# First projections of two attentions moved into the layer ahead, and semaphores cleared one layer later

## Chip, cores and metric

The program runs on the 8 cores of one Trainium2 chip, the same instructions on each, with its own share of the tokens and no exchange between cores. The time is device microseconds of the slowest core; a run's time is somewhat longer than the span from the first to the last instruction of that core. The engines are TensorE (PE; PEld is its loading of weights), VectorE (DVE), ScalarE (ACT), GpSimd (POOL) and SyncE (SP), which issues DMAs and clears semaphores.

## What is computed

Two macaron blocks on x (2 x 1024 tokens of 256 features); `norm` is a LayerNorm without weights.

```
x = x + 0.5 * moe(norm(x))               # 8 experts, top 2, and one shared
x = x + softmax_attention(norm(x))       # 16 query heads, 4 key heads, rotary, biases
x = x + 0.5 * moe(norm(x))
x = x + 0.5 * ternary_ffn(norm(x))       # SwiGLU with ternary weights
x = x + squared_attention(norm(x))       # q, k through gamma, beta and a LayerNorm per head
x = x + 0.5 * ternary_ffn(norm(x))
```

## The kernel before

Each core computes the layers in front of the last attention for all 1024 tokens of its batch, and the rest for its own 256. The tokens stand in 8 tiles of 128; a chunk is 4 tiles (512 tokens, `CH`), and there are two. Each layer is one or more `Block`s: in a block every engine has a program of its own, written out by hand, with waits on semaphores; at a block's end every engine arrives at a barrier and is released from it. The scheduling is by hand: `Beside` holds steps of other layers (weight preparation, the next layer's normalization) that an engine runs behind a numbered step of a layer's loop.

`program` runs six layers, each inside `k.layer()`. Semaphores that a layer makes are entered in `self.used`; when the layer is done, `layer` opens one more block (line 106) in which SyncE clears them (line 111), so each layer ends with two barriers.

The output of a layer is normalized for the next one by a `Norm`. For the first chunk (`n = 0`) that is done beside the layer's own last steps, and the transposed result (`XT`, chunk 0) is there before the layer ends. The second chunk's sums come last: VectorE adds them into X and takes statistics at the layer's end, and `norm.stats`, `norm.rstd` (GpSimd), `norm.normalize`, `norm.turn` (transposes on TensorE, line 452) and `norm.high` (ScalarE, line 457) stand at the start of the next layer.

`softmax_attention` starts (line 1305) with `project(0)` and `project(1)` on TensorE (line 1316): keys and the first queries of chunk 0, fp32, 128 x 512, two matmuls each, into PSUM banks 0 and 1. ScalarE copies them with their bias (`high`, line 1447), VectorE takes the remainder (`low`, line 1508), and `stack(t)` (line 1331) spreads them over partitions; ScalarE empties the even stacks, VectorE the odd ones (line 1303). `project(2)` needs the second chunk; from it VectorE forms the difference of the two key chunks (line 1572), and the rest of the attention follows from there.

`feature_project` starts the squared attention (line 1899): for each chunk it projects four blocks `m` of queries and keys (line 1920; for chunk 0 in the order 2, 3, 0, 1, with the second chunk's transposes ahead of 0), squares them on ScalarE (line 1967), sums groups (line 1929), takes a square root (line 1969) and scales.

In `experts`, TensorE's loop over `STEPS + LEAD + LAG` steps ends with the down projections (line 635); in `ternary_ffn` with the down projections (line 917) and the sums of squares (line 906).

## Time and profile before

| | us |
|---|---|
| three runs, median | 656.02 (655.05 to 656.48) |
| the profiled execution: its time | 657.37 |
| its slowest core (6): span | 654.5 |
| spans of the eight cores | 647.2 to 654.5 |
| TensorE busy, core 6 | 538.2 (82%) |
| VectorE busy | 442.6 (68%) |
| ScalarE busy | 370.2 (57%) |
| GpSimd busy | 194.9 (30%) |

All stretches are counted from the span's start. A busy share is a mean over six layers with different limits; what a piece of work is worth at a layer's boundary is read there, from the order of events on each engine. A matmul of fp32 operands shows as two entries.

### The profile page before, as it was taken

The numbers are of one execution on the slowest core, as the hardware profiler recorded it, in microseconds if no ns is written. First come the engines' busy times: TensorE is split into PE (matmuls) and PEld (weight loads), VectorE is DVE, ScalarE is ACT, GpSimd is POOL, SyncE is SP. The second block draws the span as 40 slices with busy tenths as digits, with TensorE's granted clock in tenths as the row PEclk, the third lists the DMA queues.
The fourth block names the chain that finished last, engine by engine and source line by source line (L and its number), as shares of the span: only waits on it lengthen the run. The fifth ranks groups of instructions, "written<-read, shape, count | busy, mean of one in ns | idle before, by whom it ended". The sixth has DMA issues, their size and how long they took to land. (4 is left out here: it accounts for less than half of the span.)

```text
span 654.5 us, 9520 instructions; the slowest of 8 cores (647.2 to 654.5 us)
## 1 busy us (share of the span) xinstructions
PE 538.2 (82%) x3310; PEld 248.3 (38%) x3310; DVE 442.6 (68%) x931; ACT 370.2 (57%) x567; POOL 194.9 (30%) x207
## 2 busy tenths in 40 slices
PE   0588879878989999999986669989689859799956
PEld 0334445532322222222232335556445435433435
DVE  3579997767769889989922357998865754362234
ACT  0656552336568888888877144544356525477624
POOL 1106774340014532132233001575035543000003
PEclk9699999789979999999999679999989989899979
DMA  8490000000000000000000000000000000000000
GB/s 233 130 271 2 1 1 2 0 25 11 9 2 10 1 1 1 2 1 1 2 1 0 1 1 2 1 2 1 1 1 0 1 3 0 0 17 1 2 1 17
DMA packets 8275, 12.36 MB, mean 19 GB/s; under 512 B 3700, under 2 KB 6324, under 8 KB 7972
## 3 DMA queue, kind: packets, MB, share of 16 engines
q1 hardware_dynamic: 7700, 11.24, 6.0%
q10 hardware_dynamic: 528, 0.52, 0.3%
q8 instruction: 26, 0.43, 0.3%
q14 instruction: 21, 0.17, 0.1%
HBM read 11.43 MB, written 0.26 MB: 18 GB/s over the span
## 5 line engine op out<-in xcount | busy, mean ns | idle before, releaser
L1499 ACT ACTIVATE pt<-banks 128x1024 f32<-128x1024 f32 x128 | 124.1, 1027 | 6.3 <-PE banks L1376 6.1
L1528 DVE TENSOR_REDUCE maxima<-banks 128x1 f32<-128x512 f32 x156 | 100.0, 682 | 11.4 <-PE banks L1363 11.1
L613 PE MATMUL banks<-x_high,w 128*128 128x512 f16 x208 | 80.8, 389 | 5.1 <-DVE moe_s L698 5.1
L613 PE MATMUL banks<-x_low,w 128*128 128x512 f16 x208 | 80.5, 387 | 0.0
L1389 PE MATMUL banks<-pt,v_aug 128*32 128x512 f32 x512 | 69.9, 618 | 9.8 <-POOL pt L1636 7.7
L1363 PE MATMUL banks<-k_stack,q_stack 48*128 48x512 f16 x206 | 65.9, 391 | 5.6 <-DVE o L1558 1.4
L635 PE MATMUL banks<-w,moe_h_halves 128*128 128x256 bf16 x416 | 56.5, 281 | 15.3 <-DVE moe_h_halves L703 12.7
L1376 PE MATMUL banks<-q_stack,k_stack 58*128 58x512 f16 x256 | 64.5, 389 | 0.7 <-ACT pt L1499 0.6
L680 ACT ACTIVATE moe_s<-banks 128x512 f32<-128x512 f32 x52 | 30.7, 595 | 45.8 <-PE banks L613 45.8
L1636 POOL TENSOR_TENSOR pt<-pt,mask_factor 128x512 f32<-128x512 f32 x32 | 40.5, 1266 | 47.9 <-ACT pt L1499 47.9
L635 PEld LDWEIGHTS banks<-w,moe_h_halves 128*128 128x128 f16 x416 | 40.1, 101 | 35.5 <-DVE moe_h_halves L703 21.2
L703 DVE TENSOR_TENSOR moe_h_halves<-moe_h,moe_h_halves 128x512 f16<-128x512 f32 x52 | 50.9, 978 | 1.4 <-ACT moe_h_halves L669 0.8
L669 ACT ACTIVATE moe_h_halves<-moe_h 128x512 f16<-128x512 f32 x52 | 32.6, 627 | 31.5 <-DVE moe_h L711 28.7
L698 DVE SCALAR_TENSOR_TENSOR moe_s<-banks,moe_scale,moe_s 128x512 f32<-128x512 f32 x52 | 38.5, 744 | 11.9 <-PE banks L613 7.8
L1458 ACT ACTIVATE positive_difference<-banks 128x512 f32<-128x512 f32 x50 | 29.1, 596 | 30.0 <-PE banks L1363 29.9
L1363 PEld LDWEIGHTS banks<-k_stack,q_stack 48*128 48x128 f16 x206 | 16.9, 94 | 66.6 <-DVE maxima L1525 23.1
L896 PE MATMUL banks<-x_high,wq_ternary 128*128 128x512 f16 (+1 forms) x96 | 34.7, 370 | 6.5 <-PEq L106 5.2
L1525 DVE CUSTOM_DVE_ANT_0 positive_difference<-banks,positive_difference 128x512 f32<-128x512 f32 x50 | 33.7, 684 | 9.2 <-PE banks L1363 8.5
L711 DVE TENSOR_TENSOR moe_h<-banks,moe_s 128x512 f32<-128x512 f32 x52 | 35.5, 682 | 3.0 <-PE banks L623 2.6
L2163 ACT ACTIVATE pt<-banks 128x512 f32<-128x512 f32 x48 | 28.3, 598 | 12.0 <-PE banks L2122 11.0
L896 PE MATMUL banks<-x_low,wq_ternary 128*128 128x512 f16 (+1 forms) x96 | 34.6, 369 | 0.0
L1619 POOL TENSOR_SCALAR max_scaled<-row_maxima 128x8 f32<-128x8 f32 x16 | 3.7, 234 | 97.9 <-DVE row_maxima L1536 97.5
(324 smaller groups left out, 962.2 us busy)
## 6 DMA issues: line engine op xcount, KB each, us to landing
w<-in_w SPq DMA_DIRECT2D x3, 832.0 KB, 9.5
w_gate_up<-in_w_gate_up SPq DMA_DIRECT2D x1, 2048.0 KB, 11.2
q_stack<-max_rows SPq DMA_DIRECT2D x128, 0.5 KB
w_proj<-in_w_proj SPq DMA_DIRECT2D x1, 1024.0 KB, 14.6
x<-in_x SPq DMA_DIRECT2D x1, 512.0 KB, 8.0
x<-in_x ACTq DMA_DIRECT2D x1, 512.0 KB, 8.5
wqk<-in_wqk SPq DMA_DIRECT2D x1, 512.0 KB, 11.4
copies<-in_copies SPq DMA_DIRECT2D x1, 512.0 KB, 6.6
```

The source lines that it names most:

```text
L613: mm = pe.matmul(PS[:, bank, :], w[:, d, cols], src[:, d, n * CH:(n + 1) * CH], start=(d == 0 and q == 0), stop=(d == 1 and q == 1))
L635: mm = pe.matmul(Y[:, j, :], HP[:, b, part, j * P:(j + 1) * P], W["w2"][:, c, :], start=(c == 0 and part == 0 and j % 2 == 0), stop=(c == ...
L698: dve.scalar_tensor_tensor(out=S[:, b, :], in0=PS[:, 2 + s % 2, :], scalar=hs.scale[:, c:c + 1], in1=S[:, b, :], op0=ALU.mult, op1=ALU.mul ...
L703: dve.tensor_tensor(HP[:, s % 2, 1, :], H[:, s % 2, :], HP[:, s % 2, 0, :], ALU.subtract).then_inc(halves_ready, 1)
L711: dve.tensor_tensor(H[:, s % 2, :], PS[:, 4, :], S[:, s % RING, :], ALU.mult).then_inc(h_ready, 1)
L896: mm = pe.matmul(PS[:, bank, 0:CH], GU[:, d, cols_at(off + c * P, P)], src[:, d, n * CH:(n + 1) * CH], start=(d == 0 and q == 0), stop=(d ...
L1363: pe.matmul(take("max", a), QS[rows, p, j * P:(j + 1) * P], keys, start=True, stop=True).then_inc(a_ready, 1)
L1376: pe.matmul(PS[:, g, :], KS[rows, unit, st * P:(st + 1) * P], QS[rows, p, :], start=True, stop=True).then_inc(score_ready, 1)
L1389: mm = pe.matmul(PO[32 * g:32 * g + 32, :], VA[:, ev % NKV, st, :], PT[:, r % 2, g, :], start=(st == 0), stop=True, skip_group_check=True)
L1499: act.activation(PT[:, r % 2, heads, :], PS[:, heads, :], ACT.Exp).then_inc(exp_done, 1)
L1528: dve.tensor_reduce(M[:, p, cols_at(TPC * e + j, 1), half], PS[:, RING["max", a][0], :], X_AX, ALU.max).then_inc(max_done, 1)
L1636: pool.tensor_tensor(probs, probs, factor[:, :].unsqueeze(1).broadcast_to([P, GRP, P]), ALU.mult).then_inc(masked, 1)
```

## The change

Three edits. The clear block at each layer's end goes: semaphores are kept (`held`) through the next layer, and SyncE clears them at that layer's start (`clear_retired`). The last layer's are no longer cleared by the program. TensorE's program of the first MoE layer ends with `project(0)` and `project(1)` of the softmax attention, that of the first ternary layer with the projections of blocks 2 and 3 of the squared attention. In the softmax attention the four key stacks, and the work that feeds and empties them, are written ahead of the second chunk's normalization.

```
     def layer(self):
         outer, self.stack, self.used = self.stack, ExitStack(), []
+        semaphores, self.semaphores = self.semaphores, ExitStack()
         with self.stack:
             yield
-            with self.nc.Block() as block:
-                @block.sync
-                def _(sp):
-                    for numbers in runs(handle.num for handle in self.used):
-                        sp.sem_clear(numbers)
-        self.stack = outer
+        assert not self.retired
+        self.held.close()
+        self.held, self.retired, self.used = self.semaphores, self.used, []
+        self.stack, self.semaphores = outer, semaphores
+
+    def clear_retired(self, sp):
+        for numbers in runs(handle.num for handle in self.retired):
+            sp.sem_clear(numbers)
+        self.retired = []
...
# experts, ternary_ffn, softmax_attention, feature_project: first on SyncE
+                k.clear_retired(sp)
...
# experts, end of TensorE's program
+                if squared is not None:
+                    pe.wait_ge(silu_ready, STEPS)
+                    beside.run("pe", STEPS + LEAD + LAG, pe)
...
# ternary_ffn, end of TensorE's program
+                beside.run("pe", STEPS + LAG, pe)
...
# RopeWeights
+    def project(self, pe, XT, n, m, bank):
+        for d in range(KD):
+            mm = pe.matmul(bank, self.WT[:, d, m * P:(m + 1) * P], XT[:, d, cols_at(n * CH, CH)], start=(d == 0), stop=(d == 1))
+        mm.then_inc(self.projected, 1)
...
# softmax_attention, TensorE
-                pe.wait_ge(rope.ready, 4)
-                project(0)
-                project(1)
+                for t in range(TPC):
+                    stack(t)
                 for d in range(KD):
                     norm.turn(pe, NCH - 1, d)
-                for t in range(EARLY_STACKS):
+                for t in range(TPC, EARLY_STACKS):
                     stack(t)
...
# softmax_attention, ScalarE
                 act.activation(DIF[:, :], PS[:, PROJECT_BANKS[0], :], ACT.Copy).then_inc(keys_copied, 1)
+                for t in range(0, TPC, 2):
+                    empty(t)
                 for d in range(KD):
                     norm.high(act, NCH - 1, d)
-                for t in range(0, EARLY_STACKS, 2):
+                for t in range(TPC, EARLY_STACKS, 2):
                     empty(t)
...
# softmax_attention, VectorE
                 norm.stats(dve, NCH - 1)
+                low(0)
                 norm.normalize(dve, NCH - 1)
                 dve.memset(M[:, :, :, :], -3e38).then_inc(maxima_set, 1)
-                low(0)
                 low(1)
...
# FeatureWeights
+    def project(self, pe, XT, m, tokens, bank):
+        for d in range(KD):
+            mm = pe.matmul(bank, self.WT[:, d, m, :], XT[:, d, tokens], start=(d == 0), stop=(d == 1))
+        mm.then_inc(self.y_psum, 1)
...
# feature_project, TensorE
-                        for d in range(KD):
-                            mm = pe.matmul(PS[:, m, 0:w], WT[:, d, m, :], XT[:, d, n * CH:n * CH + w],
-                                           start=(d == 0), stop=(d == 1))
-                        mm.then_inc(y_psum, 1)
+                        if n or m in blocks[2:]:
+                            weights.project(pe, XT, m, cols_at(n * CH, w), PS[:, m, 0:w])
...
# program
+                last = NCH * JC + LEAD + 2
+                beside.add("pe", last, lambda pe: for_softmax.wait(pe, 0))
+                beside.add("pe", last, lambda pe: pe.wait_ge(rope.ready, 4))
+                for i in range(2):
+                    beside.add("pe", last, lambda pe, i=i: rope.project(pe, XT, *PROJECT_ORDER[i], PS[:, PROJECT_BANKS[i], :]))
...
+        beside.add("pe", NCH * FC + 2, lambda pe: for_squared.wait(pe, 0))
+        for m in (2, 3):
+            beside.add("pe", NCH * FC + 2, lambda pe, m=m: feature_weights.project(pe, XT, m, slice(0, CH), PS[:, m, :]))
```

TensorE's program at the boundary between the first MoE layer and the softmax attention, with the semaphores that a row waits for; a branch stands at each block's edge (the second one behind the barrier). Before:

```order
L635 MATMUL banks<-w_15,moe_h_halves 128x256 [waits halves_ready_249]
L635 MATMUL banks<-w_15,moe_h_halves 128x256 x7
L589 UNCONDITIONAL_BRANCH
L1307 UNCONDITIONAL_BRANCH [waits barrier_Pool_Activation_PE_DVE_SP_release]
L1316 MATMUL banks<-x_turned,wqk_t 128x512 [waits rope_weights_ready_158]
L1316 MATMUL banks<-x_turned,wqk_t 128x512 x3
L452 MATMUL banks<-identf,ln_softmax_xn 128x128 [waits ln_softmax_hi_ready_75,ln_softmax_xn_ready_73]
L452 MATMUL banks<-identf,ln_softmax_xn 128x128 x3
L452 MATMUL banks<-identf,ln_softmax_xn 128x128 [waits ln_softmax_hi_ready_75,ln_softmax_xn_ready_73]
L452 MATMUL banks<-identf,ln_softmax_xn 128x128 x3
L1331 MATMUL banks<-qk_parts,stacks 128x512 [waits low_part_287]
L1331 MATMUL banks<-qk_parts,stacks 128x512
```

The same place in the changed program:

```order
L641 MATMUL banks<-w_15,moe_h_halves 128x256 [waits halves_ready_251]
L641 MATMUL banks<-w_15,moe_h_halves 128x256 x7
L1202 MATMUL banks<-x_turned,wqk_t 128x512 [waits rope_weights_ready_158,ln_softmax_hi_ready_75,silu_ready_247]
L1202 MATMUL banks<-x_turned,wqk_t 128x512 x3
L594 UNCONDITIONAL_BRANCH
L1329 UNCONDITIONAL_BRANCH [waits barrier_Pool_Activation_PE_DVE_SP_release]
L1350 MATMUL banks<-qk_parts,stacks 128x512 [waits low_part_288]
L1350 MATMUL banks<-qk_parts,stacks 128x512
```

The four projections stand ahead of the barrier, and the key stacks (eight matmuls; the first two are shown) ahead of the second chunk's transposes.

VectorE's program behind that barrier, from the last small statistic of the second chunk to the key difference. Before:

```order
L423 SCALAR_TENSOR_TENSOR ln_softmax_w_66<-ln_softmax_w_64,ln_softmax_w_65 128x4 [waits ln_softmax_step_70]
L438 TENSOR_SCALAR ln_softmax_xn<-x,ln_softmax_w_61,ln_softmax_w_67 128x256 [waits ln_softmax_xt_ready_74,ln_softmax_rstd_ready_72]
L438 TENSOR_SCALAR ln_softmax_xn<-x,ln_softmax_w_61,ln_softmax_w_67 128x256 x3
L1565 MEMSET maxima 128x256
L1508 SCALAR_TENSOR_TENSOR qk_parts<-banks,bqk_t,qk_parts 128x512 [waits high_part_286] x2
L1303 CAST k_stack<-banks 128x512 [waits stack_in_psum_288] x2
L1303 CAST q_stack<-banks 128x512 [waits stack_in_psum_288] x2
L1572 SCALAR_TENSOR_TENSOR k_difference<-banks,k_difference 128x512 [waits first_keys_copied_298,projected_285]
```

In the changed program:

```order
L428 SCALAR_TENSOR_TENSOR ln_softmax_w_66<-ln_softmax_w_64,ln_softmax_w_65 128x4 [waits ln_softmax_step_70]
L1528 SCALAR_TENSOR_TENSOR qk_parts<-banks,bqk_t,qk_parts 128x512 [waits high_part_287]
L443 TENSOR_SCALAR ln_softmax_xn<-x,ln_softmax_w_61,ln_softmax_w_67 128x256 [waits ln_softmax_xt_ready_74,ln_softmax_rstd_ready_72]
L443 TENSOR_SCALAR ln_softmax_xn<-x,ln_softmax_w_61,ln_softmax_w_67 128x256 x3
L1586 MEMSET maxima 128x256
L1528 SCALAR_TENSOR_TENSOR qk_parts<-banks,bqk_t,qk_parts 128x512 [waits high_part_287]
L1325 CAST k_stack<-banks 128x512 [waits stack_in_psum_289] x2
L1325 CAST q_stack<-banks 128x512 [waits stack_in_psum_289] x2
L1592 SCALAR_TENSOR_TENSOR k_difference<-banks,k_difference 128x512 [waits first_keys_copied_299,projected_159]
```

The first low part moved ahead of the normalization; the rest keeps its order.

TensorE's program at the boundary between the first ternary layer and the squared attention, without waits. Before:

```order
L906 MATMUL banks<-ones,ff_ss 128x1 x4
L872 UNCONDITIONAL_BRANCH
L1909 UNCONDITIONAL_BRANCH
L1920 MATMUL banks<-x_turned,wqk_t 128x512 x4
L452 MATMUL banks<-identf,ln_squared_xn 128x128 x8
L1920 MATMUL banks<-x_turned,wqk_t 128x256 x4
L1929 MATMUL banks<-y_sq,group_sum 32x512 x2
```

In the changed program:

```order
L921 MATMUL banks<-ones,ff_ss 128x1 x4
L1846 MATMUL banks<-x_turned,wqk_t 128x512 x4
L881 UNCONDITIONAL_BRANCH
L1940 UNCONDITIONAL_BRANCH
L457 MATMUL banks<-identf,ln_squared_xn 128x128 x8
L1846 MATMUL banks<-x_turned,wqk_t 128x256 x4
L1958 MATMUL banks<-y_sq,group_sum 32x512 x2
```

The four 512-wide matmuls moved ahead of the barrier; nothing else changed its place.

## Rows read from the trace of the kernel before

**Rows 1.** List of cores: span and mean granted clock.

```profile
core 6: 654.5 us, clock 0.939
```

**Rows 2.** Block ends by line: VectorE's releases, count, ns, first and last start (us).

```profile
L589 DVEq EVENT_SEMAPHORE  x2: 21/21/21, 137.5 to 475.4; - x2
...
L1751 DVEq EVENT_SEMAPHORE  x2: 21/21/21, 379.8 to 634.5; - x2
...
L872 DVEq EVENT_SEMAPHORE  x2: 21/21/21, 534.0 to 654.1; - x2
...
L106 DVEq EVENT_SEMAPHORE  x2: 21/21/21, 380.5 to 475.8; - x2
...
L106 DVEq EVENT_SEMAPHORE  x2: 21/21/21, 634.8 to 654.5; - x2
```

**Rows 3.** Timeline of core 6, first boundary: start, us, engine, line, tiles, idle before.

```profile
132.35 2.18 PE L635 MATMUL banks<-w,moe_h_halves 128*128 128x256 bf16 x16 [0.38 <-DVE moe_h_halves L703]
...
135.89 1.41 DVE L159 BATCH_NORM_STATS2 token_stats<-x 128x6 f32<-128x256 f32 x4
...
137.97 0.17 DVE L415 TENSOR_TENSOR ln_softmax_w<-token_stats 128x4 f32<-128x4 f32 x1 [0.67 <-PEq L106]
137.97 5.34 PE L1316 MATMUL banks<-x_turned,wqk_t 128*128 128x512 f32 x8 [3.44 <-PEq L106]
...
140.00 1.38 DVE L438 TENSOR_SCALAR ln_softmax_xn<-x,ln_softmax_w,ln_softmax_w 128x256 f32<-128x256 f32 x4 [1.17 <-POOL ln_softmax_w L428]
...
141.70 0.69 ACT L1447 ACTIVATE qk_parts<-banks,bqk_t 128x512 f16<-128x512 f32 x1 [9.00 <-PE banks L1316]
...
142.42 0.75 DVE L1508 SCALAR_TENSOR_TENSOR qk_parts<-banks,bqk_t,qk_parts 128x512 f16<-128x512 f32 x1 [0.77 <-ACT qk_parts L1447]
...
143.15 1.04 PE L452 MATMUL banks<-identf,ln_softmax_xn 128*128 128x128 f32 x8
...
144.02 1.89 PE L1331 MATMUL banks<-qk_parts,stacks 128*128 128x512 f16 x8
...
145.09 0.69 DVE L1303 CAST k_stack<-banks 128x512 f16<-128x512 f32 x1 [0.26 <-PE banks L1331]
...
147.85 1.88 PE L1316 MATMUL banks<-x_turned,wqk_t 128*128 128x512 f32 x4
...
149.77 0.69 DVE L1572 SCALAR_TENSOR_TENSOR k_difference<-banks,k_difference 128x512 f32<-128x512 f32 x1 [1.02 <-PE banks L1316]
```

**Rows 4.** Timeline of core 5, TensorE, the same projections.

```profile
134.85 3.67 PE L1316 MATMUL banks<-x_turned,wqk_t 128*128 128x512 f32 x8 [3.44 <-PEq L106]
```

**Rows 5.** Windows of core 6: busy PE, PEld, DVE, ACT, POOL; granted clock; DMA.

```profile
136.00:137.00 1.00, 0.00 (x0) 0.00 (x0) 1.00 (x4) 0.00 (x0) 0.00 (x0) 1.00 0.00 0
...
138.00:139.00 1.00, 1.00 (x2) 0.48 (x3) 0.76 (x7) 0.00 (x0) 0.09 (x1) 0.50 0.17 34
...
532.00:533.00 1.00, 0.00 (x0) 0.00 (x0) 0.96 (x3) 0.00 (x0) 0.00 (x0) 1.00 0.00 0
```

**Rows 6.** Timeline of core 6, boundary ahead of the squared attention.

```profile
528.32 1.02 PE L906 MATMUL banks<-ones,ff_ss 128*128 128x1 f32 x8
...
534.54 6.73 PE L1920 MATMUL banks<-x_turned,wqk_t 128*128 128x512 f32 x8 [5.20 <-PEq L106]
...
536.52 1.38 DVE L438 TENSOR_SCALAR ln_squared_xn<-x,ln_squared_w,ln_squared_w 128x256 f32<-128x256 f32 x4 [1.12 <-POOL ln_squared_w L428]
...
541.98 1.89 PE L1920 MATMUL banks<-x_turned,wqk_t 128*128 128x256 f32 x8
...
543.80 2.77 PE L1929 MATMUL banks<-y_sq,group_sum 128*32 128x512 f32 x8
...
545.03 1.28 ACT L1969 ACT_TABLE_LOAD   x1
...
546.61 0.68 ACT L1969 ACTIVATE deviation<-banks,eps 32x512 f32<-32x512 f32 x1 [0.30 <-PE banks L1929]
...
554.10 5.40 PE L1920 MATMUL banks<-x_turned,wqk_t 128*128 128x512 f32 x8
```

More of the change, by code:

```diff
@@ L86, in __init__ @@
         self.stack = ExitStack()
-        self.used = []
+        self.used, self.retired = [], []
+        self.held, self.semaphores = ExitStack(), ExitStack()
         self.n = 0
@@ L95, in sem @@
         self.n += 1
-        handle = self.stack.enter_context(self.nc.semaphore(f"{name}_{self.n}"))
+        handle = self.semaphores.enter_context(self.nc.semaphore(f"{name}_{self.n}"))
         self.used.append(handle)
@@ L872, in ternary_ffn, with _ @@
         with nc.Block() as block:
+            if out is None:
+                @block.sync
+                def _(sp):
+                    k.clear_retired(sp)
             if out is not None:
@@ L876, in _ @@
                 def _(sp):
+                    k.clear_retired(sp)
                     xv = out.rearrange("(i p) d -> p i d", p=P)
@@ L1083, in __init__ @@
         self.ready = k.sem("rope_weights_ready")
+        self.projected = k.sem("projected")
     def zero(self, pool):
@@ L1225, in softmax_attention @@
     RING = ring_places()
-    WT, BT = rope.WT, rope.BT
+    BT = rope.BT
     Wv, bv, PK = L["wv"], L["bv"], L["stacks"]
@@ L1249, in softmax_attention @@
         factor = k.sb(ctx, "mask_factor", [P, P], F32)
-        projected = k.sem("projected")
+        projected = rope.projected
         high_ready = k.sem("high_part")
@@ L1314, in project @@
                         pe.wait_ge(subtracted, 1)
[L1315 to L1318 removed]
+                    rope.project(pe, XT, n, m, PS[:, PROJECT_BANKS[i], :])
                 def stack(t):
@@ L1657, in _ @@
             def _(sp):
+                k.clear_retired(sp)
                 sp.dma_start(bo[:, :], dram["bo"]).then_inc(bias_loaded, 16)
@@ L1876, in feature_project @@
             "wv1", "group_sum", "group_spread", "eps", "copies", "seen"))
-        WT, BT = weights.WT, weights.BT
+        BT = weights.BT
         q_zeroed = k.sem("q_zeroed")
@@ L1884, in feature_project @@
         RS = spare[0:GR, 0:2 * CH].rearrange("p (a n) -> p a n", a=2)
-        y_psum = k.sem("y_psum")
+        y_psum = weights.y_psum
         y_ready = k.sem("y_ready")
@@ L1899, in feature_project, with _ @@
         with nc.Block() as block:
+            @block.sync
+            def _(sp):
+                k.clear_retired(sp)
             @block.gpsimd
@@ L1918, in _ @@
                         w = width(m)
-                        for d in range(KD):
-                            mm = pe.matmul(PS[:, m, 0:w], WT[:, d, m, :], XT[:, d, n * CH:n * CH + w],
-                                           start=(d == 0), stop=(d == 1))
-                        mm.then_inc(y_psum, 1)
+                        if n or m in blocks[2:]:
+                            weights.project(pe, XT, m, cols_at(n * CH, w), PS[:, m, 0:w])
                     if n:
```

3 lines of the change are left out of this document (1 added, 2 removed).

## The prediction

> **What bounds the kernel now.** I read the list of cores first: one program runs on eight cores and the time is that of the slowest, here core 6 with a span of 654.5 us [rows 1]. Its execution took 657.37 us, so 2.87 us lie around the span; the runs shown have a median of 656.02, 1.35 below this execution, and I carry a difference worked out on this trace over to that median unchanged.
>
> The program is a row of six layers, each ending where the last of five engines arrives. So I then read the releases of the semaphores at the layers' ends [rows 2]. At each end there are two releases: that of the layer's own last block, and, behind it, that of the block that clears semaphores. The reader should see that nothing is computed between the two.
>
> Third, the timeline across the first boundary that the change touches [rows 3]. TensorE ends its last down projection at 132.35 + 2.18 = 134.53 and does nothing until 137.97, while VectorE adds sums and takes statistics until 135.89 + 1.41 = 137.30. Then the two first projections hold TensorE for 5.34 us, ScalarE's first bias copy can begin only at 141.70, and the transposes of the second half, whose input VectorE had finished at 140.00 + 1.38 = 141.38, begin only at 143.15. VectorE's key difference, on which all that follows hangs, is at 149.77. The same projections took 3.67 us on core 5 [rows 4]. The windows say why core 6 was slower: the granted clock is 1.00 through the idle stretch and 0.50 when work resumes [rows 5].
>
> Last, the boundary in front of the squared attention [rows 6]: TensorE ends at 528.32 + 1.02 = 529.34, waits until 534.54, and then takes 6.73 us for two projections, nearly all at half clock.
>
> **The change, part by part.**
>
> *Semaphores cleared in the next layer.* SP's clears move ahead of its DMAs or into a block that is otherwise empty on SP; five clear blocks between layers and one at the end go. At four of the six ends nothing else changes. There the gaps between the two releases are 379.8 to 380.5, 475.4 to 475.8, 634.5 to 634.8 and 654.1 to 654.5 [rows 2]: 0.7 + 0.4 + 0.3 + 0.4 = **1.8 us**. What hides the clears is that no engine waits for SP early in a layer; uncovered, they would cost those 1.8 again. Bounds: 0.9 if half comes back as a colder or longer first wait, 1.8 as the rows have it. I take 1.8. The other two ends are counted in the next two parts.
>
> *First projections of the softmax attention.* The four matmuls (eight passes in the trace) follow the last down projection at about 134.4. The clock is full there [rows 5], so they take core 5's 3.67 us [rows 4] and end at 138.1, behind VectorE's 137.30: TensorE becomes the last to arrive. Before, the layer's release came at 137.5, 0.2 behind VectorE's 137.30, and the first instruction at 137.97, 0.47 behind that; some 0.4 of it is the second block's end, as at 475.4 to 475.8 [rows 2]. So VectorE starts at about 138.35, 0.4 **later** than before. What it gains: ScalarE's bias copies (0.69 each) run from 138.35, VectorE's first low part (0.75) follows at about 139.25, and the four key stacks (1.89) run on TensorE from 140.15, under the normalization. That now ends 3.41 after VectorE's start (137.97 to 141.38), at 141.8; clearing the maxima and the second low part bring VectorE to 142.85; two of its copies (0.69 each) to 144.25; then the eighth stack (a quarter of 1.89) and the third projection (1.88) end at 146.75, and the key difference starts at 146.8 in place of 149.77: **−3.0 us** at full clock.
>
> The unknown is the clock. TensorE now idles from 138.1 to 140.15. If it drops soon after that, transposes (1.04), the first of the query stacks and the wait for ScalarE take about 1.3 more: −1.7. If it stays at half through the third projection, the stacks add 1.0 and the projection 1.9 to that: +1.2. A core whose projections all ran at half, as the 6.73 of [rows 6], gains 1.4 more, −4.4; core 5, whose took 1.67 less, gains only 1.3. I take **−2.7**, near full clock, since 2.0 idle is well under the 3.44 after which core 5 still went on at full rate [rows 4].
>
> *First projections of the squared attention.* They start at 529.35; the clock is 1.00 there [rows 5], so they end by 533.0, ahead of VectorE, and hold up nobody. The layer's own release at 534.0 [rows 2] now counts, so what began at 534.54 begins at 534.1, and the normalization ends at 536.52 + 1.38 − 0.43 = 537.5, and the transposes start at once instead of behind two slow projections. At full clock: transposes 1.04, projections of the query blocks 1.89, ScalarE's rest 545.03 − 543.87 = 1.16, table load 1.28: ScalarE's square root at 542.9, not 546.61, −3.7. But TensorE has then been idle for over 4 us, as it had been before the 6.73, so it starts at half. With 3.4 us of it, as at 137.97, the last query block arrives near 541.9, the group sums (2.77) end near 544.5: −2.1. With 6.1 us of it, as at 534.54: −0.7. I take **−1.7**.
>
> The second half's projections (5.40 at 554.10) ran partly at half: all full they would take 3.5 (−1.9), all at half 6.7 (+1.3). They keep the same thin matmuls ahead of them but shift against the clock's steps. I take **+0.6**.
>
> Sum: −1.8 − 2.7 − 1.7 + 0.6 = **−5.6**: 651.8 for this execution, 650.4 for the median.
>
> **A rule against the change.** TensorE was at half after both idle stretches [rows 3, 5, 6]. The Trainium skill (TensorE: Matmul & The Clock Gate, section "HAM oscillation — how this bites in real kernels") says that a wait between bursts lets the clock fall, so that every next burst starts cold, and that work should be put so that such waits don't arise; the trace agrees with the fall. The change opens a wait right behind each moved burst, and by that rule both heads run at half clock, which is the second rival.
>
> **Rivals.**
> - *Half clock in both heads:* −1.8 − 1.7 − 0.7 + 1.3 = −2.9, so 653.1. For it: both new waits end where a critical burst begins. Against it: the first is only 2 us.
> - *Full clock in both:* −1.8 − 3.0 − 3.7 − 1.9 = −10.4, so 645.6. Against it: idle stretches of 3.4 and 5.2 on core 6 were followed by half clock.
> - *The moved matmuls were hidden anyway* (the normalization sets both heads): only the clears pay, less the 0.4 that VectorE starts later: −1.4, so 654.6. Against it: the transposes waited 1.8 us with their input ready.
> - *Slower:* at the end of the first layer the clock falls before the projections. They take twice 3.67, VectorE starts at 142, and the head, 8.45 at full clock (138.35 to 146.8), gets 4.5 longer at half: the key difference about 155, +5.2, which outweighs 1.8 + 1.7 − 0.6 and gives about +2.3, 658.3. It decides as soon as the loss in this head passes 2.9. Against it: 1.00 in the windows until 137.
>
> **How the numbers follow.** Forecast 0.47, half clock 0.25, full clock 0.12, hidden 0.10, slower 0.06. The forecast's own bounds, from −1.8 − 4.4 − 2.1 − 1.9 to −0.9 − 1.3 − 0.7 + 1.3, are 645.8 to 654.4. The range 646.8 to 654.0 takes in the forecast, the half clock and a part of its neighbours. A measurement of this kernel tells about 0.2% (1.3 us) from nothing. Faster: 0.47 + 0.25 + 0.12 + 0.07 of the hidden case = 0.91; within: 0.03; slower: 0.06.
>
> **What would show it.** Right: one release at each layer's end; on core 6 about 3 us less from VectorE's first statistic to the key difference, with TensorE's projections ahead of the release at 3.67 us; 1.5 to 2 us less to the first square root of the squared attention. Wrong: a granted clock of 0.50 over the key stacks or the third projection; projections longer than 4 us ahead of the release; second projections of the squared attention far from 5.4.

## The result, and the profile after

The changed kernel took 649.62 us (median of 4 executions, 648.92 to 651.10), the kernel before 656.25 beside it (4 executions, 655.05 to 657.22): a ratio of 0.9907, 95% interval 0.9891 to 0.9924, so 6.6 us less. The forecast was 650.4, which is 5.6 less. The profiled execution took 648.92, its slowest core 647.1, and 1.8 us lay around the span (2.87 before).

A time is that of the slowest of eight cores, which moves by a microsecond or two with where each core's clock happens to fall, so the comparisons below also use the mean span over the cores. Where two neighbouring cores of an execution were both over 4 us above the median core of their kernel, that pair is left out of the spans, though the times still hold it. The bounds (±) are 1.96 standard errors over cores, taken as independent.

The list of cores, which answers to [rows 1]: the two cores that had been slowest, 6 and 1 (654.5 and 653.9), are among the others, and the slowest is core 4.

```profile
core 1: 647.0 us, clock 0.946
...
core 4: 647.1 us, clock 0.956
...
core 6: 644.7 us, clock 0.959
```

The releases of VectorE at the ends of layers on core 4 (count, ns, first and last start in us) answer to [rows 2]. There is one at each end, and none of the block that cleared.

```profile
L594 DVEq EVENT_SEMAPHORE  x2: 21/21/21, 135.5 to 470.5; - x2
...
L1772 DVEq EVENT_SEMAPHORE  x2: 21/21/21, 375.6 to 628.0; - x2
...
L881 DVEq EVENT_SEMAPHORE  x2: 21/21/21, 528.8 to 647.1; - x2
```

The timeline of core 4 over the first boundary answers to [rows 3]. The projections run behind the last down projection, ahead of the release, and end at 131.69 + 3.60 = 135.29, behind VectorE's 133.22 + 1.41 = 134.63. The key stacks run while VectorE normalizes, and the key difference comes at 143.80.

```profile
131.69 3.60 PE L1202 MATMUL banks<-x_turned,wqk_t 128*128 128x512 f32 x8
...
133.22 1.41 DVE L164 BATCH_NORM_STATS2 token_stats<-x 128x6 f32<-128x256 f32 x4
...
135.62 0.17 DVE L420 TENSOR_TENSOR ln_softmax_w<-token_stats 128x4 f32<-128x4 f32 x1 [1.00 <-PEq L594]
...
137.20 1.90 PE L1350 MATMUL banks<-qk_parts,stacks 128*128 128x512 f16 x8 [1.91 <-DVE qk_parts L1528]
...
137.65 1.38 DVE L443 TENSOR_SCALAR ln_softmax_xn<-x,ln_softmax_w,ln_softmax_w 128x256 f32<-128x256 f32 x4 [0.51 <-POOL ln_softmax_w L433]
...
141.88 1.88 PE L1202 MATMUL banks<-x_turned,wqk_t 128*128 128x512 f32 x4
...
143.80 0.69 DVE L1592 SCALAR_TENSOR_TENSOR k_difference<-banks,k_difference 128x512 f32<-128x512 f32 x1 [1.02 <-PE banks L1202]
```

The windows of core 4 (busy PE, PEld, DVE, ACT, POOL, then the granted clock) answer to [rows 5]. Read the clock: 1.00 through the softmax head; 1.00 through the idle stretch in front of the squared attention, then 0.50 when TensorE resumes, and 0.50 again over the second projections.

```profile
137.00:141.00 4.00, 3.80 (x20) 1.94 (x21) 3.49 (x9) 3.01 (x6) 2.46 (x5) 1.00 0.27 84
141.00:144.00 3.00, 2.76 (x9) 1.05 (x7) 1.62 (x4) 0.95 (x2) 3.00 (x1) 1.00 0.03 5
...
529.00:531.00 2.00, 0.00 (x0) 0.00 (x0) 0.81 (x8) 2.00 (x4) 1.01 (x1) 1.00 0.00 0
...
533.00:535.00 2.00, 2.00 (x9) 1.82 (x8) 0.00 (x0) 1.19 (x2) 2.00 (x1) 0.50 0.03 8
549.00:552.00 3.00, 3.00 (x5) 1.06 (x4) 0.10 (x1) 0.66 (x2) 0.00 (x0) 0.50 0.00 0
```

The timeline of core 4 around the squared attention's head answers to [rows 6]. The first projections lie ahead of the release and take 3.68 in place of 6.73; TensorE then waits 4.63, and the transposes and the 256-wide projections behind that wait take 1.79 and 2.92, where the latter had taken 1.89 [rows 6] and the same transposes 1.04 in the other head [rows 3]. The second half's projections take 6.40 in place of 5.40.

```profile
523.97 3.68 PE L1846 MATMUL banks<-x_turned,wqk_t 128*128 128x512 f32 x8
...
527.13 1.41 DVE L164 BATCH_NORM_STATS2 token_stats<-x 128x6 f32<-128x256 f32 x4
...
532.28 1.79 PE L457 MATMUL banks<-identf,ln_squared_xn 128*128 128x128 f32 x8 [4.63 <-DVE ln_squared_xn L443]
533.86 2.92 PE L1846 MATMUL banks<-x_turned,wqk_t 128*128 128x256 f32 x8
...
540.23 3.34 DVE L2022 RECIPROCAL w<-deviation 32x512 f32<-32x512 f32 x1 [8.00 <-ACT deviation L1998]
...
547.52 6.40 PE L1846 MATMUL banks<-x_turned,wqk_t 128*128 128x512 f32 x8
```

Where the time went is seen best by stage. The table is worked out from the timelines of the eight cores of each profile (of six where a pair was left out), mean in us. The columns: end of the statistics of the first layer; from there to the key difference; to the second mixture's first gate matmul; to the first feed-forward matmul; to the end of that layer's statistics; to the first reciprocal of the squared attention; to its second; to the own feed-forward's first matmul; to the end; the span.

```
                    stat1  head   body   moe2   ffn1   head2  recip  rest   last  | span
before             135.13 12.41 231.82  95.45  57.55  13.45  15.33  70.89  18.98 | 651.01
changed            135.10  9.17 230.81  95.11  57.33  11.65  16.40  71.43  18.92 | 645.91
clears             134.92 11.71 230.26  95.10  57.92  12.14  16.91  71.25  18.91 | 649.11
softmax            135.07  9.86 231.98  95.44  57.64  12.94  15.84  71.00  18.92 | 648.69
squared            135.34 11.97 231.37  95.44  57.63  12.74  15.81  72.03  19.52 | 651.85
old order          135.34 12.23 231.30  95.10  57.54  11.70  16.65  71.28  18.95 | 650.08
clears + softmax   135.84  9.17 230.31  95.10  57.53  11.85  16.77  71.17  18.87 | 646.61
both projections   135.26 10.02 231.62  95.44  57.71  12.52  16.21  71.83  19.12 | 649.74
filled head (6)    135.36  9.17 230.15  95.10  57.19  10.01  14.76  71.26  18.90 | 641.90
values first (6)   135.36  9.17 231.32  95.10  57.19  10.87  13.28  72.69  18.95 | 643.93
all filled         135.78  9.17 229.29  96.84  56.06  10.01  16.34  70.51  17.23 | 641.23
```

Changed less before: the head −3.24, the softmax body −1.01, the second mixture −0.34, the first feed-forward −0.22; then the squared head −1.80, and behind it +1.07 and +0.54; the last stage −0.06. From the end of the statistics in front of the squared attention to the end of the program, the last four columns, it is 118.65 before and 118.40 after. **All of the gain is made ahead of the squared attention.** Each row is one execution; the softmax body alone lies at 230.04, 230.81 and 231.15 in the three profiles of the changed kernel, so a difference under about 1 us in that column says little.

### The profile page after: what moved, and what is told of

The parts are those of the page before. It is cut to its first block and busy times, and to the rows that moved or that the text cites. A ratio compares the mean times of both kernels' runs of the same rounds, so it can differ in the third digit from the quotient of the medians.

```text
span 647.1 us, 9436 instructions; the slowest of 8 cores (644.7 to 647.1 us)
## 1 busy us (share of the span) xinstructions
PE 533.7 (82%) x3293; PEld 244.8 (38%) x3310; DVE 441.4 (68%) x931; ACT 371.1 (57%) x567; POOL 195.7 (30%) x207
## 5 line engine op out<-in xcount | busy, mean ns | idle before, releaser
L1548 DVE TENSOR_REDUCE maxima<-banks 128x1 f32<-128x512 f32 x156 | 100.1, 682 | 12.5 <-PE banks L1382 12.2
L1382 PE MATMUL banks<-k_stack,q_stack 48*128 48x512 f16 x206 | 67.2, 398 | 5.7 <-DVE o L1578 1.4
L641 PE MATMUL banks<-w,moe_h_halves 128*128 128x256 bf16 x416 | 54.1, 273 | 17.2 <-DVE moe_h_halves L712 14.7
L641 PEld LDWEIGHTS banks<-w,moe_h_halves 128*128 128x128 f16 x416 | 38.6, 98 | 36.1 <-DVE moe_h_halves L712 23.4
L2192 ACT ACTIVATE pt<-banks 128x512 f32<-128x512 f32 x48 | 28.3, 598 | 11.8 <-PE banks L2151 10.8
L983 POOL TENSOR_TENSOR ff_ss<-ff_ss,ff_sq 128x512 f32<-128x512 f32 (+1 forms) x21 | 26.4, 1257 | 21.6 <-ACT ff_sq L955 21.5
## 6 DMA issues: line engine op xcount, KB each, us to landing
wqk<-in_wqk SPq DMA_DIRECT2D x1, 512.0 KB, 11.1
```

Source lines behind the costliest of these rows:

```text
L641: mm = pe.matmul(Y[:, j, :], HP[:, b, part, j * P:(j + 1) * P], W["w2"][:, c, :], start=(c == 0 and part == 0 and j % 2 == 0), stop=(c == ...
L1382: pe.matmul(take("max", a), QS[rows, p, j * P:(j + 1) * P], keys, start=True, stop=True).then_inc(a_ready, 1)
L1548: dve.tensor_reduce(M[:, p, cols_at(TPC * e + j, 1), half], PS[:, RING["max", a][0], :], X_AX, ALU.max).then_inc(max_done, 1)
```

## The experiments

The mean spans, by set (each set ran on one chip with its own executions of the kernel before):

| kernel | mean span | less before | ratio of times, 95% |
|---|---|---|---|
| set 1: before | 651.34 ±0.22 | | |
| clears alone | 649.45 ±0.40 | −1.9 | 0.9975 (0.9965 to 0.9986) |
| softmax alone | 649.42 ±0.33 | −1.9 | 0.9976 (0.9965 to 0.9988) |
| squared alone | 652.53 ±0.45 | +1.2 | 1.0024 (1.0013 to 1.0035) |
| changed, old order | 649.93 ±0.37 | −1.4 | 0.9967 (0.9951 to 0.9984) |
| set 2: before | 651.76 ±0.24 | | |
| clears + softmax | 646.37 ±0.58 | −5.4 | 0.9887 (0.9800 to 0.9974) |
| both projections | 650.19 ±0.45 | −1.6 | 0.9972 (0.9891 to 1.0054) |
| changed | 646.53 ±0.42 | −5.2 | 0.9967 (0.9889 to 1.0045) |
| filled head | 642.92 ±0.59 | −8.8 | 1.0029 (0.9936 to 1.0122) |
| set 3: before | 651.98 ±0.36 | | |
| changed | 646.34 ±0.41 | −5.6 | 0.9888 (0.9836 to 0.9940) |
| filled head | 643.08 ±0.52 | −8.9 | 0.9877 (0.9810 to 0.9945) |
| values first | 643.23 ±0.56 | −8.8 | 0.9845 (0.9793 to 0.9897) |
| all filled | 641.06 ±0.89 | −10.9 | 0.9828 (0.9759 to 0.9898) |

**Clears alone.** The diff is that of the core's `layer` and `clear_retired`, with its call at the start of SP's program in each layer; nothing else.

```
             yield
-            with self.nc.Block() as block:
-                @block.sync
-                def _(sp):
-                    for numbers in runs(handle.num for handle in self.used):
-                        sp.sem_clear(numbers)
```

> The kernel before with the clears alone moved: no projection is moved, no order changed. Theory (the parts add up, each with its own term): the gaps between the two releases at the six ends of layers on core 6 of the kernel before are 0.4 + 0.7 + 0.4 + 0.4 + 0.3 + 0.4 = 2.6 us; they go, so the mean over the eight cores' spans falls by 1.8 to 2.6 us and the time by 1 to 3, since the slowest core also depends on where its granted clock falls. Rival (the wait comes back as a first wait in the next layer): mean span within 0.5 us of before. Second rival (most of the gain of the whole change is the clears): 4 us or more.

Measured −1.9: the size held, at its lower edge, but not every term of the theory. Stage by stage the pairs of releases are gone where they were (the second mixture 95.45 to 95.10), but the four stages behind the first feed-forward layer are not shorter: 118.65 before, 12.14 + 16.91 + 71.25 + 18.91 = 119.21 here, though three releases lie in them. And the squared attention's head is 1.31 shorter and the next stage 1.58 longer, although no projection was moved. On all eight cores TensorE's wait is 4.75 in place of 5.20, the first projections take 5.57 to 5.93 in place of 6.57 to 6.73, and the second half's 6.36 to 6.56 in place of 5.40.

**Softmax projections alone.**

```
+                last = NCH * JC + LEAD + 2
...
+                for i in range(2):
+                    beside.add("pe", last, lambda pe, i=i: rope.project(pe, XT, *PROJECT_ORDER[i], PS[:, PROJECT_BANKS[i], :]))
...
+                for t in range(TPC):
+                    stack(t)
                 for d in range(KD):
                     norm.turn(pe, NCH - 1, d)
```

> The kernel before with the softmax attention's first two projections moved and its head reordered; the blocks that clear semaphores stay, the squared attention is as before. Theory: from the end of the last down projection to the key difference 15.24 us on core 6 before and about 12.1 in the changed kernel, which lacks 0.4 of clearing there; so 12.5, and the mean span falls by 2.7 us, the time by 1.5 to 4. Rival (the moved matmuls were hidden anyway): mean span within 0.5 of before. Rival (half clock when TensorE comes back from its new wait): granted clock 0.50 over the key stacks and the mean span down by 1 at most.

Six of eight cores showed 9.5 from the end of the statistics to the key difference, as expected; cores 3 and 5 showed 10.85. TensorE on core 3, and on core 0, which kept the clock:

```profile
133.38 3.60 PE L1189 MATMUL banks<-x_turned,wqk_t 128*128 128x512 f32 x8
139.23 3.16 PE L1337 MATMUL banks<-qk_parts,stacks 128*128 128x512 f16 x8 [2.25 <-DVE qk_parts L1515]
142.19 1.50 PE L452 MATMUL banks<-identf,ln_softmax_xn 128*128 128x128 f32 x8
```

```profile
131.32 3.60 PE L1189 MATMUL banks<-x_turned,wqk_t 128*128 128x512 f32 x8
137.16 1.90 PE L1337 MATMUL banks<-qk_parts,stacks 128*128 128x512 f16 x8 [2.25 <-DVE qk_parts L1515]
139.05 1.09 PE L452 MATMUL banks<-identf,ln_softmax_xn 128*128 128x128 f32 x8
```

The same wait of 2.25 us ends at full clock on the one and at half on the other (stacks 1.90 or 3.16). The mean span fell by 1.9 and not 2.7: 0.3 of the difference is these two cores (8-core mean 9.86 against 9.5), and the rest is open.

**Squared projections alone.**

```
+        for m in (2, 3):
+            beside.add("pe", NCH * FC + 2, lambda pe, m=m: feature_weights.project(pe, XT, m, slice(0, CH), PS[:, m, :]))
```

> The kernel before with the squared attention's first two projections moved alone. Theory (gain in the head, part of it given back by the clock in the second half): from the squares' last matmul to the first reciprocal 17.98 us on core 6 before, about 16.1 in the changed kernel plus 0.4 for the clearing block: 1.5 less on every core. Behind it the way from the first reciprocal to the second is 15.3 on cores that have the clock as before and 16.8 on others, as five of the eight cores of the changed kernel do. So the mean span falls by 0.2 to 1.0 us and the time by 0 to 1.5. Rival (the gain is kept): mean span down by 1.5 or more, second projections at 5.4. Rival (nothing gained in the head): 17.5 us or more there.

It made the kernel slower by 1.2 us of mean span. On core 0:

```profile
525.97 3.68 PE L1826 MATMUL banks<-x_turned,wqk_t 128*128 128x512 f32 x8
534.72 1.97 PE L452 MATMUL banks<-identf,ln_squared_xn 128*128 128x128 f32 x8 [5.07 <-DVE ln_squared_xn L438]
536.48 3.62 PE L1826 MATMUL banks<-x_turned,wqk_t 128*128 128x256 f32 x8
```

The moved projections run at 3.68, full clock, but the 5.07 us of waiting that they leave are followed by half clock over what is next: 1.97 and 3.62 in place of 1.04 and 1.89. On five cores the head is 13.3 to 13.4, as before; on the other three it is 11.8, and these pay 16.6 in place of 15.3 between the two reciprocals. Behind that, 72.03 + 19.52 against 70.89 + 18.98. The expectation's fall of 0.2 to 1.0 was wrong in sign.

**The changed kernel with the old order in the softmax head.**

```
-                for t in range(TPC):
-                    stack(t)
                 for d in range(KD):
                     norm.turn(pe, NCH - 1, d)
-                for t in range(TPC, EARLY_STACKS):
+                for t in range(EARLY_STACKS):
                     stack(t)
```

> The changed kernel with the softmax attention's head in its old order: transposes of the second half ahead of the key stacks, ScalarE's and VectorE's copies to match; everything else as changed. Theory (the order is half of the gain of this head): the normalization still ends some 3.4 us after VectorE's start, transposes 1.04, then eight stacks 3.9 and the third projection 1.9 behind it, so from VectorE's first statistic to the key difference about 10.3 us in place of 8.18 at full clock, and up to 12 if the clock falls over the wait of 3.8 us that TensorE then has: mean span 2 to 4 us above the changed kernel's, that is 1 to 3 below before. Rival (the move alone does it): 8.2 to 9 us there and a time equal to the changed kernel's.

The head takes 12.23 in place of 9.17 (10.3 to 12 were expected), and the whole gains 1.4 where the changed kernel gains 5.2 to 5.6. TensorE on core 4:

```profile
131.94 3.60 PE L1202 MATMUL banks<-x_turned,wqk_t 128*128 128x512 f32 x8
139.32 1.36 PE L457 MATMUL banks<-identf,ln_softmax_xn 128*128 128x128 f32 x8 [3.78 <-DVE ln_softmax_xn L443]
140.47 5.08 PE L1350 MATMUL banks<-qk_parts,stacks 128*128 128x512 f16 x16
```

With the transposes first TensorE waits 3.78 for the normalization and, on six of the eight cores, goes on at half (on the other two the head is 11.1). The move alone buys nothing over the clears alone (12.23 against 11.71 in the head): it needs the work that the new order puts into the wait.

**Clears and softmax projections, without the squared part** (the two diffs above together).

> The changed kernel without its part at the squared attention: clears moved and softmax projections moved, head reordered; the squared attention's projections stay in its own block. Theory (the clears help the softmax head keep the clock: TensorE's wait between its moved projections and the key stacks is 1.9 us with the clears gone and 2.3 with them, and two of the eight cores of the softmax-only kernel lost 1.3 us there): more than the sum of the two alone, which is 1.9 + 1.9 = 3.8 us of mean span; 4.5 to 5.5 below before, head 9.17 us on all cores from the end of the statistics to the key difference. Rival (the parts add up): 3.8 below, and then the squared part must be worth 1.1 in the changed kernel although alone it cost 1.1. Rival (the squared part is what the clears need): 3.3 or less.

As the theory had it, 5.4 below before, against 3.8 for the sum of the two alone, and as much as the whole change (646.37 ±0.58 against 646.53 ±0.42): the squared part is worth nothing in the changed kernel. Although its projections are not moved, the squared head is 11.85 (11.65 in the changed kernel) and the second half's projections take 6.22 to 6.46 on all eight cores. On core 1, the first half's and the second half's:

```profile
528.87 5.78 PE L1944 MATMUL banks<-x_turned,wqk_t 128*128 128x512 f32 x8 [4.75 <-PEq L881]
...
548.00 6.46 PE L1944 MATMUL banks<-x_turned,wqk_t 128*128 128x512 f32 x8
```

TensorE waits 1.91 in the softmax head here, and all eight cores keep the clock: 9.17 on each.

**Both pairs of projections, with the blocks that clear left in.**

> Both pairs of projections moved and the softmax head reordered, with the blocks that clear semaphores left in. Theory (clears are needed for the softmax head on every core): softmax head 9.5 on most cores and 10.8 on some; the squared part on top costs what it cost alone: mean span 0 to 1.5 below before (the two alone: 1.9 below and 1.1 above). Rival (the two projections belong together, the clears bring their own 1.9 only): 3.0 below before.

1.6 below before, just outside the theory's range, and 3.7 above the changed kernel. The softmax head lost its clock on three of eight cores (10.85 in place of 9.52), so that of the 16 cores on which the wait was 2.25 to 2.33 (two profiles), 5 lost the clock, and of the 64 on which it was 1.91 (eight profiles of five kernels), 4, all of them in pairs left out of the spans.

**The changed kernel again**, in sets 2 and 3.

> The changed kernel once more, beside the parts on the same chip. Theory (its gain is more than that of its parts, because of where the granted clock falls): mean span 4.5 to 5.2 below before, time 5.5 to 6.8 below, and the slowest core nearer to the mean than before (1.6 in place of 2.4). Rival (the first four executions were lucky): mean span 3 to 4 below before, time 3 to 5 below.

> The changed kernel beside the three that follow, as their measure. Theory (the whole gains more than its parts): undisturbed cores 4.5 to 5.5 us below before, as in the two earlier sets (5.2), time 5 to 6.5 below. Rival (lucky sets): 3 to 4 below.

5.2 and 5.6 below before by mean span: no luck of the first set. The gain in time was 6.4 in set 3 (650.30 against 656.72); in set 2 the times do not tell the kernels apart.

**The squared head filled**: 3.5 matmuls, whose results nothing reads, over TensorE's wait.

```
                         if n == 0 and m == blocks[2]:
+                            for wide in (CH, CH, CH, CH // 2):
+                                pe.matmul(PS[:, 0, 0:wide], weights.WT[:, 0, 2, :], XT[:, 0, 0:wide], start=True, stop=True)
                             for d in range(KD):
```

> The changed kernel with 3.5 matmuls of 128x512 more on TensorE in the squared attention's head, between the release and the transposes, into a bank that is written over later: no work of the result, only TensorE kept busy over its wait of 4.6 us. Theory (that wait is why the clock is half over the transposes and the 256-wide projections): granted clock 1.00 there, from the end of the statistics to the first reciprocal 10.0 to 10.6 in place of 11.7; and if the half clock does not come back later, 14.0 in place of 16.4 (mean) to the second reciprocal: mean span 2 to 4 below the changed kernel's. Rival (the half clock only moves on): head shorter by 1 to 1.5, and as much longer behind it, mean span within 0.5 of the changed kernel's. Rival (the clock does not follow TensorE's own wait): head unchanged at 11.7.

> The kernel with 3.5 matmuls more over TensorE's wait in the squared attention's head, once more: its first set had hardly an undisturbed execution. Theory (the wait causes the half clock there, and what it takes from the head it gives back later): undisturbed cores 3 to 4 below the changed kernel, head 10.0 and first to second reciprocal 15.3 or less on most cores. Rival (the half clock moves on): within 0.5 of the changed kernel. Rival (work that is only there to keep TensorE busy slows the dies down): more of the executions disturbed than of the changed kernel's.

TensorE on core 6 in set 3, the added matmuls at L1946:

```profile
525.68 3.24 PE L1946 MATMUL banks<-x_turned,wqk_t 128*128 128x512 f32 x8 [1.21 <-PEq L881]
529.10 1.09 PE L457 MATMUL banks<-identf,ln_squared_xn 128*128 128x128 f32 x8 [0.18 <-DVE ln_squared_xn L443]
530.03 1.89 PE L1846 MATMUL banks<-x_turned,wqk_t 128*128 128x256 f32 x8
...
542.14 5.40 PE L1846 MATMUL banks<-x_turned,wqk_t 128*128 128x512 f32 x8
```

Transposes and 256-wide projections are back at 1.09 and 1.89, the head at 10.01 in place of 11.65. Between the reciprocals it is 15.33 on some of the cores left in and 13.63 on others, never 16.8. The mean span is 3.6 (±0.7) and 3.3 (±0.7) below the changed kernel, in two sets. So the wait is what brings the half clock there: nothing else was changed, and the added work lies off the path. As a time the gain is not shown: the ratios to the kernel before overlap with those of the changed kernel in both sets. Nor is the last rival settled: 50 of 96 cores of the filled kernel were left out in set 2 and 6 of 56 in set 3, against 30 and 2 of the changed one.

The granted clock over the three stages of the squared attention, from the end of the statistics to the first reciprocal, to the second, and on to the copies of rows: the kernel before (core 6), the changed one (core 4), the filled one (core 6).

```profile
533.80:547.30 13.50, 12.76 (x36) 6.42 (x37) 2.17 (x11) 6.93 (x12) 8.01 (x4) 0.75 0.01 2
547.30:562.60 15.30, 14.34 (x38) 6.48 (x37) 7.35 (x9) 6.49 (x11) 0.00 (x0) 0.89 0.00 0
562.60:573.80 11.20, 8.27 (x34) 5.26 (x33) 7.37 (x7) 4.25 (x8) 0.00 (x0) 0.74 0.00 0
```

```profile
528.50:540.20 11.70, 7.92 (x28) 5.17 (x29) 2.22 (x12) 7.26 (x12) 8.01 (x4) 0.85 0.00 1
540.20:557.10 16.90, 15.93 (x38) 7.20 (x37) 7.37 (x10) 6.50 (x11) 0.00 (x0) 0.80 0.00 0
557.10:568.50 11.40, 8.47 (x35) 5.34 (x34) 7.38 (x8) 4.49 (x8) 0.00 (x0) 0.77 0.00 0
```

```profile
525.40:535.40 10.00, 9.54 (x36) 5.28 (x37) 2.20 (x12) 7.15 (x12) 7.30 (x4) 1.00 0.01 2
535.40:550.70 15.30, 14.33 (x38) 6.49 (x37) 7.32 (x10) 6.50 (x11) 0.71 (x1) 0.89 0.00 0
550.70:562.10 11.40, 8.47 (x37) 5.25 (x36) 8.22 (x9) 4.82 (x9) 0.00 (x0) 0.88 0.00 0
```

The change raises the clock of the head from 0.75 to 0.85 and lowers that of the next stage from 0.89 to 0.80. Filled, the head has 1.00 and the next stage still 0.89.

**Values first**: useful work in the same wait. The first half's value projections go into the head, the second half's two projections ahead of the first spread.

```
+                            values(0, 0)
+                            values(0, 1, (0,))
                             for d in range(KD):
                                 norm.turn(pe, NCH - 1, d)
+                            values(0, 1, (1,))
...
+                        for m in BLOCKS[1]:
+                            weights.project(pe, XT, m, cols_at(CH, CH), PS[:, m, :])
                     pe.wait_ge(rs_ready, n + 1)
```

The memory's ones are set only in the columns that values don't write, so that ScalarE need not wait for GpSimd.

> The changed kernel with the squared attention's work in another order, nothing added: the value projections of the first half (16 matmuls, 3.72 us) stand in TensorE's wait of 4.6 us in the head, and the second half's two projections, which now take 5.0 to 6.4 us behind the first spread, stand ahead of it, under the reciprocal of 3.34 us. Theory (the gain of the head comes to nothing because it only moves work towards the second projections, which set the pace between the two reciprocals): head 10.0 to 10.5 in place of 11.7, first to second reciprocal 10.5 to 12.5 in place of 16.4, undisturbed cores 5 to 8 us below the changed kernel. Rival (ScalarE and VectorE set the pace there): first to second reciprocal 14 or more, 2 to 3 below the changed kernel. Rival (the new wait of TensorE under the second reciprocal lets the clock fall over the copies): as the theory, less 2.

3.1 below the changed kernel, not 5 to 8. TensorE on core 6:

```profile
532.26 1.09 PE L457 MATMUL banks<-identf,ln_squared_xn 128*128 128x128 f32 x8 [0.59 <-DVE ln_squared_xn L443]
...
538.57 3.70 PE L1846 MATMUL banks<-x_turned,wqk_t 128*128 128x512 f32 x8
...
555.80 3.24 PE L1989 MATMUL banks<-w,group_spread 32*128 32x512 f32 x4 [2.22 <-DVE w L2035]
561.47 3.57 PE L2068 MATMUL banks<-y_parts,copies 128*128 128x256 f16 x16 [2.44 <-PEq L1925]
```

The second projections do leave the path (3.70, under the reciprocal), and between the reciprocals it is 13.0 on five of the six cores left in. The head is 10.87, above the 10.0 to 10.5 expected, as four of the value matmuls stand behind the transposes. But TensorE now waits 2.22 under the second reciprocal, and the spread behind it takes 3.24 where it had taken 1.98: the second rival, and the rest stage is 72.69 against 71.43. It also missed 10.5 to 12.5 because ScalarE starts the second half's bias copies only behind all four high parts of the first.

**All filled**: matmuls of the same kind over six more waits, one of them for example

```
+                else:
+                    pe.wait_ge(prod_ready, STEPS)
+                    for _ in range(12):
+                        pe.matmul(PS[:, 0, :], W["w1"][:, 0, 0:P], XH[:, 0, CH:2 * CH], start=True, stop=True)
```

> The kernel with the filled squared head, and TensorE kept busy in the same way, with matmuls whose results nothing reads, over six more of its waits: between the maxima and the first scores of the softmax attention (3.0 us), ahead of and behind the transposes that end each attention (4.6 and 1.7, 3.6 and 1.4 us), at the end of the second mixture of experts (3.2), behind the squared attention's last spread (2.4). Theory (each of these waits is what brings the half clock behind it): 3.5 us less in the softmax attention (the lucky cores that keep the clock there take 227.0 for it in place of 230 to 232), 1.3 in the feed-forward layer behind the second mixture, 1 to 3 at each of the other places: undisturbed cores 7 to 12 below the kernel with the filled head alone. Rival (the half clock comes at other places in its stead): 0 to 3 below. Rival (the chip takes back what it grants): more disturbed executions, and a time no better than the changed kernel's.

The fastest kernel of the study by mean span, 2.0 ±1.0 below the filled head and 5.3 ±1.0 below the changed kernel; expected were 7 to 12 below the filled head. Two places paid in full on every core: the first feed-forward layer 56.06 in place of 57.2, the last stage 17.23 in place of 18.9. The softmax body fell to 226.24 on two cores and stayed at 230.6 to 230.8 on five. And the second mixture got longer, 96.84 in place of 95.10: a wait that was not filled, for the routing, is now followed by half clock (0.61 where these take 0.38). TensorE comes to it sooner, and it lasts 3.73 where it was 2.03 to 2.71 with the filled head alone. On core 0:

```profile
378.60 0.61 PE L619 MATMUL banks<-x_high,w 128*128 128x512 f16 x1 [3.73 <-DVE moe_s L711]
```

So the first rival, that the half clock comes at other places in its stead, is part of the answer.

## Why the prediction was right, and which step failed

*The clears.* Right in part: there is one release at each end, and the two ends ahead of the squared attention whose length can be read apart shortened as the pairs said. The softmax body is 0.6 to 0.8 shorter among cores with the same clock (232.34 to 232.58 against 231.77 to 231.89; 230.73 to 230.80 against 229.96 to 230.13), where 0.7 was counted, and the second mixture 0.34, where 0.4 was. The other 0.7 of the 1.8, at the two ends behind it, does not show. Alone, with all six ends (2.6 by their gaps on core 6), the clears gave 1.9.

*The softmax head.* Right in its mechanism, at the full-clock end of its bounds. TensorE is the last to arrive; VectorE starts 0.99 behind its own statistics in place of 0.67 (135.62 − 134.63; 137.97 − 137.30), so 0.3 later (0.4 was said); the normalization ends 3.41 after that start, as said; the key difference comes 8.18 after it, where 8.45 were worked out (the last step adds up to 146.6 and not 146.75, which makes it 8.3). TensorE's wait was 1.91, where 2.05 were. The head gained 3.24 on average, where 2.7 were taken and 3.0 given for full clock: with 1.00 on all eight cores the term for the clock was not needed. The pairing was sharper than I had it: with the blocks that clear left in, the wait is 2.25, and 5 of 16 cores lost the clock.

*The squared attention* holds the step that failed. Its two terms, −1.7 for the head and +0.6 for the second half's projections, were counted for the moved projections: −1.1 together. The stages show −1.80 in the head, but +1.07 between the reciprocals and another +0.54 up to the own feed-forward layer, for which nothing was counted: −0.19 together. And little of that comes from the move. With the clears and the softmax projections alone the head is already 11.85 in place of 13.45, and the stage behind it 16.77 in place of 15.33; moving the squared projections changed these by −0.20 and −0.37 and the stage after them by +0.26, and the mean spans agree (646.37 and 646.53). So it is luck that −1.80 lies next to −1.7, though the transposes and projections do run at half as was taken. What the prediction had wrong is the path: the half clock that the moved projections leave behind stays on it. Over the first projections before (6.73), it lies over the transposes, the 256-wide projections and the second half's projections after (1.79, 2.92, 6.40), and the granted clocks of the two stages went from 0.75 and 0.89 to 0.85 and 0.80. What sets which of the two forms a core takes is not settled: the short head with the long second projections is on no core of the kernel before, on three of eight with the softmax projections alone, and on all sixteen of the two kernels with the clears in which the squared projections stay.

*The sum* came near by luck, as errors cancel. Behind the first feed-forward layer 1.8 were counted (−1.7 + 0.6, and 0.7 for two releases), and 0.25 came: 1.55 too much, since the two releases, too, don't show in those stages (from the output's transfer to the end of the span it is 2.54 in place of 2.94 on core 4, yet the last stage is as long as before). Ahead of it 3.8 were counted (2.7, and 1.1 for two releases), and 4.8 came: 3.24 in the head, 1.01 in the body, 0.34, and 0.22 in the first feed-forward layer, which two cores passed without half clock; the 1.01 and 0.22 are within what one execution differs from another. So −5.1 by mean span where −5.6 was forecast; in time 6.6, as the slowest core also came nearer to the mean (1.2 above it in place of 3.5 in the two profiled executions). And the assumption behind the sum, that parts add, does not hold: alone they are −1.9, −1.9 and +1.2, together −5.2 to −5.6. Where that surplus arises is not settled. Among cores with the same clock one release is worth 0.34 in the softmax head (12.49 to 12.15), so 0.35 could lie there (9.86 less 0.34, against 9.17); but in the profile of the clears alone two cores passed this head at full clock (10.45), and the means of the two parts already add up to the whole there (−0.70 and −2.55 against −3.24). The rest would lie in the stages behind it, in where the clock falls on each core.

*The rivals.* Half clock in both heads came in one: behind 1.91 us of waiting TensorE went on at 1.00, behind 4.63 at 0.50. Hidden matmuls, the third rival, hold for the softmax move without the new order, and in effect for the squared one. The rule of the Trainium skill that was weighed against the change (TensorE: Matmul & The Clock Gate, section "HAM oscillation — how this bites in real kernels"), that bursts behind a long enough wait each start cold, was borne out in the squared head: filling the wait took 3.3 to 3.6 us off the mean span, where the moved projections and three releases together had brought 0.25 from there on.

## What to carry to other kernels

Work taken out from behind a barrier on TensorE leaves a wait behind; ask whether that wait ends at full clock, and put other work of the path into it, as the new order of the softmax head does, before counting the gain. Follow a gain past the next two stages and on every core: a stretch of half clock that is avoided may come back behind the next wait. A gain of the forecast size in a stage is no proof of its cause: leave the part out and read the stage again, as the squared head shows. And measure the parts of a change alone and together, by the mean over cores, since on a chip whose clock follows the waits they need not add.

## What the runs showed of the hardware that was not expected

Matmuls whose results nothing reads lowered the mean span of the cores: 3.24 us of them in one wait by 3.3 to 3.6 us, more in six others by another 2.0 ±1.0. A wait of TensorE of 1.91 us ended at full clock on 60 of 64 cores, one of 2.25 to 2.33 on 11 of 16, so a barrier 0.34 us longer went with 1.33 us more of head on five cores (10.85 against 9.52). And in the kernel with the clears alone, where TensorE waits 0.45 us less in front of the squared attention's first projections, these are 0.9 us shorter on average and the second half's 1.1 longer, with no projection moved.
